# Scores of levels 5 and 6 as blocks on TensorE, copied into A by ScalarE

## What was changed

Masks are made for levels 0 to 4 only. At levels 5 and 6 TensorE multiplies block by block: only the h tokens s of a first half are loaded as weights, and only the h tokens t of the second half are streamed, for both heads; the result goes to the h partitions of the block by tile_position. Level 5 is thereby 8 products of 64 columns, level 6 is 4 products of 128 columns. ScalarE copies these blocks into A with plain copies, in its slots 11 (level 5, two copies of 32 partitions x 256) and 13 (level 6, one copy of 64 partitions x 512), after the level 4 copy. VectorE still scales R at both levels, but no longer waits for the copy before doing so and copies nothing. A new semaphore, a_direct, counts the ScalarE copies, and a helper, copied, picks the semaphore for a level.

```diff
@@ -88,6 +88,7 @@
     TILES = TOK // TILE
     H, HEAD = faaaa.shape
     LEVELS = 7
+    MASKED = 5
     NF, LORA = maa_w2.shape[0], maa_w2.shape[1]
     LORA_D = decay_w1.shape[1]
     E, _, F = ffn_w1.shape
@@ -138,7 +139,7 @@
         step_i = sb("step_i", [P, 1], I32)
         step_block = sb("step_block", [P, LEVELS], I32)
         step_block_f = sb("step_block_f", [P, LEVELS])
-        level_mask = sb("level_mask", [P, LEVELS, H * SUB * P // 2], U8)
+        level_mask = sb("level_mask", [P, MASKED, H * SUB * P // 2], U8)
         w1m = sb("w1m", [P, P])
         w2m = sb("w2m", [P, C])
         dw1 = sb("dw1", [P, LORA_D])
@@ -294,6 +295,17 @@
             n = TILE >> level
             at = TILE - 2 * n
             return total[:, q, at:at + n]
+
+        def copied(eng, t, lv):
+
+            if lv < 0:
+                if isinstance(t, int) and t == 0:
+                    return
+                t, lv = t - 1, lv + LEVELS
+            if lv < MASKED:
+                eng.wait_ge(S["a_copied"], MASKED * t + lv + 1)
+            else:
+                eng.wait_ge(S["a_direct"], (LEVELS - MASKED) * t + lv - MASKED + 1)
         def load_expert(eng, e, buf):
@@ -590,6 +602,15 @@
                 if slot_no == 0:
                     act.wait_ge(S["v_ready"], t + 1)
                     a.activation(V[:, p, :, :].rearrange("p j c -> p (j c)"), B4, ACT.Copy).then_inc(S["v_sb"], 1)
+                if slot_no in (2 * LEVELS - 3, 2 * LEVELS - 1):
+                    lv = slot_no // 2
+                    h = 1 << lv
+                    act.wait_ge(S["sc_ready"], LEVELS * t + lv + 1)
+                    act.wait_ge(S["a_copied"], MASKED * (t + 1))
+                    for at in range(0, P, 2 * h):
+                        last = a.activation(A[at:at + h, p, :, :, at + h:at + 2 * h],
+                                            scores[(lv + p) % 2][at:at + h, 0:H * SUB * h].rearrange("p (c h s) -> p c h s", h=H, s=h), ACT.Copy)
+                    last.then_inc(S["a_direct"], 1)
             def tail(slot_no, t, q, b):
                 if slot_no == 0:
@@ -731,11 +752,17 @@
                     pe.wait_ge(S["r_scaled"], LEVELS * t + lv)
                     pe.wait_ge(S["k_scaled"], LEVELS * t + lv)
-                until(pe, S["a_copied"], LEVELS * t + lv - 1)
+                copied(pe, t, lv - 2)
                 for c in range(SUB):
                     cs = slice(c * P, (c + 1) * P)
-                    second = R[:, p, :, cs].rearrange("p h (n two s) -> p h n two s", two=2, s=h)[:, :, :, 1, :]
-                    last = m.matmul(scores[(lv + p) % 2][:, cs], K[:, p, cs], second, start=True, stop=True)
+                    if lv < MASKED:
+                        second = R[:, p, :, cs].rearrange("p h (n two s) -> p h n two s", two=2, s=h)[:, :, :, 1, :]
+                        last = m.matmul(scores[(lv + p) % 2][:, cs], K[:, p, cs], second, start=True, stop=True)
+                    else:
+                        for at in range(0, P, 2 * h):
+                            t0 = c * P + at
+                            last = m.matmul(scores[(lv + p) % 2][at:at + h, c * H * h:(c + 1) * H * h], K[:, p, t0:t0 + h],
+                                            R[:, p, :, t0 + h:t0 + 2 * h], start=True, stop=True, tile_position=(0, at))
                 last.then_inc(S["sc_ready"], 1)
                 if lv == 0:
@@ -772,7 +799,8 @@
                     until(pe, S["x2_ready"], t)
                     pe.wait_ge(S["r_scaled"], LEVELS * t + LEVELS)
-                    pe.wait_ge(S["a_copied"], LEVELS * t + LEVELS)
+                    copied(pe, t, MASKED - 1)
+                    copied(pe, t, LEVELS - 1)
                     for c in range(SUB):
                         until(pe, S["state_ready"], SUB * t + c)
                         came_in = state[:, 0, SUB, :] if p == 1 and c == 0 else state[:, p, c, :]
@@ -898,7 +926,7 @@
                 dve.wait_ge(S["mask_step"], 1)
                 v.tensor_copy(step_block_f[:, :], step_block[:, :]).then_inc(S["mask_step"], 1)
                 dve.wait_ge(S["mask_step"], 2)
-                for lv in range(LEVELS):
+                for lv in range(MASKED):
                     last = v.tensor_scalar(level_mask[:, lv, :], half_block(lv), step_block_f[:, lv:lv + 1], None, ALU.is_equal)
                 last.then_inc(S["masks_ready"], 1)
                 dve.wait_ge(S["masks_ready"], 1)
@@ -975,7 +1003,8 @@
                 h = 1 << lv
                 dve.wait_ge(S["sc_ready"], LEVELS * t + lv + 1)
-                until(dve, S["a_copied"], LEVELS * t + lv)
+                if lv < MASKED:
+                    until(dve, S["a_copied"], MASKED * t + lv)
                 if lv == 0:
                     dve.wait_ge(S["w_ready"], t + 1)
@@ -988,6 +1017,8 @@
                     rs = slice(hd * HEAD, (hd + 1) * HEAD)
                     last = v.tensor_tensor(r2[rs, hd, :, :], r2[rs, hd, :, :], tot[rs, :].unsqueeze(2).to_broadcast([HEAD, TILE // (2 * h), h]), ALU.mult)
                 last.then_inc(S["r_scaled"], 1)
+                if lv >= MASKED:
+                    return
                 second = halves(A[:, p, :, :, :].rearrange("p c h t -> p (c h t)"), h)[:, :, 1, :]
                 v.copy_predicated(second, level_mask[:, lv, :], scores[(lv + p) % 2][:, :]).then_inc(S["a_copied"], 1)
```

More of the change, by code:

```diff
@@ L253, in build @@
             "shift_ready d1_ready d1t_ready k_ready k_sb r_ready r_sb ruk_ready v_ready v_sb d2_ready rate_ready w_ready "
-            "total_step sc_ready a_copied r_scaled k_scaled kt_ready kt_sb dg_ready dg_sb kv_ready state_ready y_ready "
+            "total_step sc_ready a_copied r_scaled k_scaled a_direct kt_ready kt_sb dg_ready dg_sb kv_ready state_ready y_ready "
             "y_sb lny_stat lny_aggr lny_eps lny_pow lny_rstd yn_ready ynT_ready ynT_sb o_ready x2_ready ln2_stat ln2_aggr ln2_eps ln2_pow ln2_rstd "
```

## What the kernel has to compute

```python
def step(S, inputs):
    rt, kt, vt, wt = inputs
    kv = kt[..., :, None] * vt[..., None, :]
    y = jnp.einsum('bhi,bhij->bhj', rt, S + u[None, :, :, None] * kv)
    S = wt[..., :, None] * S + kv
    return (S, y)
```

## Where the time went without the edit

| | |
|---|---|
| median of 3 runs | 979.62 us (979.51 to 981.43) |
| span of the profiled execution | 978.6 us |
| busy in the span: TensorE, VectorE, ScalarE, GpSimd | 768.7, 631.1, 344.3, 604.9 us |
| busy in the 31 us from 249 to 280 us: TensorE, VectorE, ScalarE, GpSimd | 26.57, 28.85, 14.05, 24.23 us |
| granted TensorE clock there | 1.00 |
| level products (L738), first and last start | 64 us and 558 us |
| making one level mask (L902), seven times in the prologue | 0.48 us |

### Its profile

How to read it: one execution, slowest core, us unless ns; L and a number is a source line. 1 busy time by engine, 2 the same in 40 slices (tenths; PEclk the granted TensorE clock), 3 DMA queues, 4 the chain that set the end, 5 groups by cost and what they waited for, 6 DMA issues and landing times. The chain is left out here.

```text
span 978.6 us, 16182 instructions
## 1 busy us (share of the span) xinstructions
PE 768.7 (79%) x4639; PEld 573.6 (59%) x4639; DVE 631.1 (64%) x2386; ACT 344.3 (35%) x711; POOL 604.9 (62%) x875
## 2 busy tenths in 40 slices
PE   3367988988898888888898661599999999999600
PEld 1044677765676666666676551377777777777500
DVE  1428999989898898989999653143344334334266
ACT  2033244454345443453444221234334333433200
POOL 6213456887788777887787766155555555555654
PEclk9768999999999999999999755799999999999955
DMA  4992000000000000000000000323322323321089
GB/s 136 358 426 96 1 2 9 18 21 15 18 22 15 20 11 23 14 23 14 17 23 15 23 23 28 93 67 78 94 67 75 100 64 83 87 74 53 29 245 269
DMA packets 75509, 69.69 MB, mean 71 GB/s; under 512 B 8878, under 2 KB 67105, under 8 KB 74418
## 3 DMA queue, kind: packets, MB, share of 16 engines
q1 hardware_dynamic: 54450, 28.48, 10.9%
q10 hardware_dynamic: 11776, 23.40, 6.2%
q0 software_dynamic: 9216, 17.07, 5.4%
HBM read 28.48 MB, written 42.53 MB: 73 GB/s over the span
## 5 line engine op out<-in xcount | busy, mean ns | idle before, releaser
L499 POOL DMA_INDIRECT back<-yo,dest x160 | 156.3, 977 | 59.6 <-issue 59.6
L635 ACT ACTIVATE hid<-bank,b_now 128x512 f32<-128x512 f32 x160 | 109.6, 687 | 178.0 <-PE bank L838 177.3
L846 PEld LDWEIGHTS bank<-w2s,hid 128*128 128x128 f32 x1280 | 149.1, 192 | 18.6 <-issue 18.6
L486 POOL DMA_INDIRECT sent<-pay,slot x128 | 133.6, 1043 | 36.2 <-issue 34.0
L846 PE MATMUL bank<-w2s,hid 128*128 128x128 f32 x1280 | 149.2, 275 | 0.0
L738 PE MATMUL scores<-R,K 128*128 128x128 f32 x896 | 130.9, 294 | 17.9 <-DVE R L989 11.6
L838 PE MATMUL bank<-gotT,w1s 128*128 128x512 f32 x320 | 144.7, 595 | 0.1
L738 PEld LDWEIGHTS scores<-R,K 128*128 128x128 f32 x896 | 117.9, 202 | 44.9 <-DVE R L989 22.5
L1110 DVE TENSOR_TENSOR yo<-bank,b_rep 128x512 f32<-128x512 f32 x40 | 27.7, 692 | 174.8 <-PE bank L846 169.4
L443 POOL TENSOR_TENSOR K<-K,total 128x256 f32<-128x256 f32 x96 | 73.0, 761 | 60.4 <-PE scores L738 60.3
L992 DVE COPY_PREDICATED A<-level_mask,scores 128x512 f32<-128x512 uint8 x112 | 99.2, 885 | 3.5
(11 more groups left out here) (184 smaller groups left out, 1444.5 us busy)
## 6 DMA issues: line engine op xcount, KB each, us to landing
sent<-hid ACTq DMA_DIRECT2D x8, 1320.0 KB, 18.5
got<-sent SPq DMA_DIRECT2D x40, 264.0 KB
back<-hid ACTq DMA_DIRECT2D x8, 1024.0 KB, 19.4
hid<-back SPq DMA_DIRECT2D x32, 256.0 KB, 4.4
x_all<-in_attn_query_dram SPq DMA_DIRECT2D x16, 256.0 KB, 2.8
out_dram<-x_all ACTq DMA_DIRECT2D x16, 256.0 KB, 4.1
back<-yo,dest POOLq DMA_INDIRECT x160
w1s<-in_ffn_w_dram SPq DMA_DIRECT2D x8, 256.0 KB, 2.8
```

Source lines behind the costliest of these rows:

```text
L486: g.indirect_dma_start(out=sent[:, :], out_offset=bass.IndirectOffsetOnAxis(ap=slot[:, q, k:k + 1], axis=0), in_=pay[:, q, k // TOPK, :], ...
L499: g.indirect_dma_start(out=back[:, :], out_offset=bass.IndirectOffsetOnAxis(ap=dest[:, i % FT, j:j + 1], axis=0), in_=yo[:, q, j, :], in_o ...
L635: a.activation(hid[:, i % 2, f, :], bank[f][:, :], ACT.Gelu_apprx_tanh, bias=b1_now[:, half, f:f + 1]).then_inc(S["gelu_ready"], 1)
L846: last = m.matmul(bank[4 + q][:, j * C:(j + 1) * C], hid[:, q, f, j * P:(j + 1) * P], w2s[:, buf, f, :], start=(f == 0), stop=(f == FB - 1))
```

## Timing with the edit

The kernel now needs 0.64% more time.

The changed kernel is slower: 989.81 us median of 9 runs (984.77 to 991.77) against 982.14 us of the kernel before, timed with it (979.51 to 986.26). The ratio is 1.0064, with a 95% interval of 1.0043 to 1.0085, so +0.4 to +0.9%. The forecast was 976.5 us with a range of 963 to 987 us. It started from 979.62 us, the median of three runs; the nine runs of the same kernel here have a median 2.5 us above that.

What follows compares the result with a forecast made beforehand. Hand-offs between engines were taken to set the pace, with VectorE busy 28.9 of 31 us per tile. Against 979.62 us, 2 us from 0.1 to 0.2 us per tile and 1 us for two masks gave 976.5 us, range 963 to 987.

Steps and rivals of the forecast that it cites:

- No engine fills the tile, hand-offs set the pace: Between prologue and experts: of 31 us per tile VectorE is busy 28.9, TensorE 26.6, so hand-offs also set the pace.
- a gain of up to 24 to 28 us: Two masked copies per tile taken from VectorE, 1.5 to 1.8 us; about 953 us if all counted, most expected handed back.
- Level 5 grows from 1.16 to 1.8 us on TensorE: TensorE at the tile seam: eight 64-column products every 0.22 us replace four of 128, costing +0.2 to +0.6 us.
- The new copy delays R by 1.0 to 1.8 us: ScalarE's level 5 copy between ynT and R makes R late; ruk, with 0.5 us slack, slides 0.5 to 1.3 us.
- 0.73 us won back at the level 6 copy: VectorE at the tile seam: the missing level 6 copy gives 0.73 us back before the next tile's first scaling.
- 0.3 us per tile would be won elsewhere: Outside the seam, VectorE comes sooner to what others wait for: some 0.3 us per tile, an estimate.
- about 3 us faster: Whole kernel: 0.1 to 0.2 us per tile, 2 us in all, plus 1 us for two masks; faster had chance 0.48.
- The rival that the prediction named as strongest: Next level 0's scores wait for late R, pushing V products and level 1 back 1 us: about 988 us; slower 0.27.

Runs made afterwards that it cites:

- second profiles: Both kernels, before and changed, profiled again unaltered on one chip: 981.3 us before and 985.6 us after, mean granted clocks 0.907 and 0.906.
- first profiles: The first profile of each unaltered kernel: a quick execution of the kernel before, 978.6 us, and the slowest of the nine of the changed kernel, 990.0 us.

## Looking back

### Why the prediction was wrong

**The main cause.** The change moved the copies of levels 5 and 6, 1.3 us per tile on ScalarE (20.9 us over 16 tiles), to an engine whose extra work the kernel feels, and took them from VectorE, whose relief brought no gain that shows. In the second profiles of the two kernels VectorE was busy for 17.2 us less in 440 us, yet the kernel got slower by 0.61% (0.34 to 0.87%) in the runs on that chip. With both copies back on VectorE, without a mask, and the narrow products kept, the ratio to the kernel before was 1.0005 (0.9980 to 1.0030). With only the level 5 copy back it was 1.0028 (1.0009 to 1.0047), against 1.0061 with both on ScalarE. And two idle ScalarE copies of the same size as those of level 5, added to the kernel before with nothing else changed, cost 2.9 us (ratio 1.0022, 1.0002 to 1.0042) in one place and 3.3 us (1.0032, 1.0013 to 1.0052) one slot later.

**"No engine fills the tile, hand-offs set the pace": right, and not taken far enough.** VectorE was busy for 28.9 of 31 us. The prediction still held a gain of up to 24 to 28 us to be there for the taking and asked how much would be handed back. No run took work from VectorE without giving it to another engine, so what its relief is worth alone was not measured. But it can be estimated: idle work cost 2.9 to 3.3 us for 0.8 us per tile, which for the 1.3 us of the real copies would be 4.7 to 5.4 us, and the whole change cost 6.2 us. That leaves nothing for the relief, though the spread of the runs allows some 3 us either way. VectorE's time turned into waits, in the second profiles 7.9 us for R from ScalarE, 3.3 us more for TensorE's output product and 2.1 us for GpSimd's decay totals.

**"Level 5 grows from 1.16 to 1.8 us on TensorE": wrong in sign.** It shrank to 0.64 us. The 0.22 us per product came from 64-column products with all 128 weight columns. In the new ones only 32 columns of the array are loaded, for alternating places, and eight products (sixteen instructions) ran in 0.64 us, 0.08 us each. The Trainium skill, TensorE: Matmul & The Clock Gate, section "Part 3: Packing small matmuls — row/col tiling", says that products in different column tiles of the array run side by side; the 0.64 us for the eight agree with that, but no run told it apart from the smaller weight loads, of which the sixteen took 0.48 us. The error was in the kernel's favour, and still brought nothing that shows: TensorE came early to level 6 and waited there, 11.0 us in 8 waits for GpSimd's scaling of K. With TensorE's full products put back and ScalarE's copies kept the ratio was 1.0094 (1.0064 to 1.0124), so the narrow products help a little beside the ScalarE copies, if anything.

**"The new copy delays R by 1.0 to 1.8 us, and ruk, the product of r, u and k for which VectorE waits until R is copied, by 0.5 to 1.3 us": right in kind, too large.** The level 5 copy took 0.74 us (0.8 to 1.2 forecast), and R came less late than that, as TensorE's level 5 had become shorter and not longer. Measured from the start of VectorE's copy of the router's logits to the end of the R copies, most tiles had 5.0 us before and 5.6 us after, and ruk started 0.3 us later.

**"0.73 us won back at the level 6 copy": right on some seams, nothing on others.** At every second seam between two tiles, inside the program's loop, VectorE stands idle before it scales R at level 0, and the profile shows nothing that it waits for. One such seam of the kernel before:

```profile
308.74 0.85 DVE L989 TENSOR_TENSOR R<-R,total 64x256 f32<-64x256 f32 x2 [0.24 <-PE scores L738]
309.62 0.74 DVE L992 COPY_PREDICATED A<-level_mask,scores 128x512 f32<-128x512 uint8 x1
311.98 1.05 DVE L989 TENSOR_TENSOR R<-R,W 64x256 f32<-64x256 f32 x1 [1.61 <-issue]
```

and one of the kernel after:

```profile
316.18 0.85 DVE L1018 TENSOR_TENSOR R<-R,total 64x256 f32<-64x256 f32 x2
319.69 0.77 DVE L1018 TENSOR_TENSOR R<-R,W 64x256 f32<-64x256 f32 x1 [2.66 <-issue]
```

From one scaling to the next it is 3.24 us before and 3.51 us after, with the copy gone. The copy had run in the shadow of that wait. That the wait is the engine's own work at the end of the loop is my reading; no run tried it. At a seam without this wait the copy's time was won: from the start of ruk to the scaling of level 0 it was 2.70 us before and 1.86 us after, in the first profiles.

**The sum.** The forecast was about 3 us faster; 6.2 us slower was measured between the means on one chip. It failed at the estimate that 0.3 us per tile would be won elsewhere, for which no run shows anything, and at the price of ScalarE's work, which the prediction followed only as far as R and which idle copies put at 0.2 us per tile for 0.8 us of it. Behind R the same engine makes the decay, the normalised input xn, V and k in one row, and the second copy (577 ns, after 4.1 us of waiting for the level 6 products over the 16 tiles) stands in it as well; the prediction gave it no term. The rival that the prediction named as strongest, a late R that pushes the products of V and level 1 back by 1 us per tile, had nearly the right time, 988 us. That was luck: 1 us in 16 tiles is 16 us, which its 8 us don't follow from, and its mechanism isn't there. In the second profiles the first product of V starts a median 7.2 us behind the start of the logits copy before the change and 7.1 us after it (13 tiles), and idle ScalarE work behind R cost as much as ahead of it.

**The clock.** The prediction had no term for it. In the changed kernel TensorE was at half rate for 8.7 us more than in the kernel before, by the means of their runs, and about 1.9 of the 6.2 us go with that. The kernel with the narrow products and both copies on VectorE had the highest clock of the variants, 0.908 against 0.904 for the kernel before beside it, so it is not the narrow products by themselves that lower it; at an equal clock that kernel would be 3.1 +- 1.2 us slower than the kernel before, and only 1.1 +- 1.6 us quicker than the changed one. So the effect of the copies' place on the total is shown, and how much of it comes by waits and how much by the clock is not.

**What stays open.** How the cost splits between the two copies: taking the level 5 copy off ScalarE brought 3.8 +- 2.9 us, and idle work of its size cost about 3 us; what the level 6 copy costs wasn't measured alone. In the changed kernel, moving the level 5 copy one slot later brought the ratio to 1.0023 (0.9987 to 1.0059), in another series than the 1.0061; in the kernel before, the place of idle work made no difference that the runs could tell. Through which hand-off ScalarE's time reaches the tile is thus not settled. What the profiles do show is that ScalarE's room ahead of V is used up. Its wait for the products of V from 130 to 560 us, before and after, second profiles:

```profile
ACT V L592 <- PE bank L745: 18.9, 13, 3.3
ACT V L604 <- PE bank L772: 4.9, 6, 2.1
```

With both copies back on VectorE it was 22.0 us, with the idle copies 9.7 us (ahead of R) and 6.6 us (behind R).

### What to carry to other kernels

In a pipeline paced by hand-offs, the busiest engine need not be the one whose time counts: before work is moved, add as much idle work as the move would bring to the engine that is to take it, and see what the kernel says. Here 0.8 us of idle work per tile on ScalarE, which was 44% busy, cost 3 us, and 1.5 us per tile taken from VectorE, which was 91% busy, won nothing that showed in the total. Before two traces are compared, look at the granted clock of several executions of each: the first pair of profiles, at 0.910 and 0.899, showed a difference half as large again as the medians did.

### What the runs showed of the hardware

Eight products of 32 weight columns and 64 streamed columns in float32, at alternating column places, took 0.64 us. Four products of 64 weight columns and 128 streamed columns, all at one place, took 1.08 us, hardly less than the 1.16 us with 128 weight columns.

A fall of the clock went with less than half its length here. TensorE ran at 1.2 GHz from about 257 to 268 us in the first profile of the changed kernel, right after a stretch in which it had been busy for 3.47 of 4 us (window, length, busy time of the five engines, granted clock):

```profile
252.00:256.00 4.00, 3.47 (x30) 3.15 (x29) 3.40 (x10) 0.93 (x2) 1.94 (x6) 1.00 0.01 2
256.00:260.00 4.00, 4.00 (x27) 4.00 (x27) 3.85 (x9) 0.00 (x0) 2.58 (x4) 0.67 0.05 17
260.00:264.00 4.00, 4.00 (x16) 3.41 (x16) 3.25 (x19) 0.00 (x0) 3.01 (x6) 0.50 0.10 34
```

Over the runs of a kernel, each microsecond at half rate went with 0.18 to 0.29 us of time (lines through the runs of the kernel before in three series and of the changed kernel in two; those of the variants, with 6 to 12 runs each, scatter from 0.03 to 0.37). The Trainium skill, TensorE: Matmul & The Clock Gate, section "Terms", takes the penalty as the time at the reduced rate times the share of pulses withheld, which is half of it at half rate; the measurements here lie below that, in a kernel in which TensorE often waits, and they decide.

A copy out of PSUM cost about the same on either engine: 32x256 took 417 ns on VectorE and 367 ns on ScalarE, 64x512 took 683 and 577 ns. Without a mask, on a quarter and half of the partitions, the copying of a level (two of the first, 0.83 us, or one of the second, 0.68 us) was hardly cheaper for VectorE than the masked copy of 128x512, often 0.73 us and 0.89 us on average.
